# The casts of six blocks for the sums of their norms: from VectorE to casting DMAs on GpSimd's queue

**Profiler page.** How to read it: one execution, slowest core, us unless ns; L and a number is a source line. 1 busy time by engine, 2 the same in 40 slices (tenths; PEclk the granted TensorE clock), 3 DMA queues, 4 the chain that set the end, 5 groups by cost and what they waited for, 6 DMA issues and landing times.

```text
span 2162.7 us, 30845 instructions; the slowest of 8 cores (2153.8 to 2162.7 us)
## 1 busy us (share of the span) xinstructions
PE 1922.3 (89%) x10184; PEld 779.2 (36%) x10184; DVE 944.6 (44%) x1373; ACT 989.3 (46%) x1307; POOL 682.9 (32%) x765
## 2 busy tenths in 40 slices
PE   5899999988977877699999999888777999999994
PEld 3233333322322322244444444323223444444441
DVE  2555555544565677634212221245674341134213
ACT  0666666775356667463211121366674531222222
POOL 3334334331256667400000000276663011001101
PEclk9999999999978989799999999999998999999997
DMA  8141010101430110144544445310002448446942
GB/s 123 20 127 21 11 20 11 40 10 31 81 94 22 59 59 1 30 68 69 89 77 68 78 78 90 77 40 21 20 1 40 74 74 160 73 88 118 173 79 78
DMA packets 42873, 134.95 MB, mean 62 GB/s; under 512 B 5856, under 2 KB 10080, under 8 KB 40928
## 3 DMA queue, kind: packets, MB, share of 16 engines
q0 software_dynamic: 28496, 98.68, 27.3%
q1 hardware_dynamic: 14224, 34.30, 4.8%
HBM read 206.46 MB, written 16.78 MB: 103 GB/s over the span
## 4 chain that ended last, share of the span: by engine, by line
PE 75%; DVE 9%; issue 7%; ACT 4%; DMA 3%; POOL 2%; DVEq 0%; ACTq 0%; POOLq 0%
PE PS L877 14%; PE PS L865 13%; PE PS L866 13%; PE PS L728 5%; PE PS L670 4%; PE PS L771 4%; PE PS L706 3%; PE PS L790 2%; PE PS L777 2%; PE PS L676 2%; DMA HF<-xT 2%; PE PS L836 2%; PE PS L683 2%; PE PS L796 1%; DVE PS L1068 1%
## 5 line engine op out<-in xcount | busy, mean ns | idle before, releaser
L865 PE MATMUL PS<-HF,POOL 128*128 128x512 bf16 x1344 | 509.4, 379 | 2.3 <-DVE XT L1093 2.3
L866 PE MATMUL PS<-HF,POOL 128*128 128x512 bf16 x1344 | 508.7, 378 | 0.0
L1213 DVE SCALAR_TENSOR_TENSOR POOL<-PS,SMALL,POOL 128x512 bf16<-128x512 f32 (+1 forms) x176 | 132.1, 750 | 418.7 <-ACT POOL L1451 418.4
L1451 ACT ACTIVATE POOL<-PS,SMALL 128x512 f32<-128x512 f32 (+1 forms) x176 | 120.9, 687 | 400.0 <-PE PS L866 391.6
L877 PE MATMUL PS<-POOL 128*128 128x512 bf16 x1344 | 295.6, 379 | 2.6 <-DMA POOL<-w2P 2.6
L1275 ACT ACTIVATE SQT<-PS,DS 128x1024 bf16<-128x1024 f32 (+1 forms) x231 | 251.5, 1120 | 93.7 <-DVE PS L966 52.3
L1690 POOL DMA_DIRECT2D POOL<-w1P x88 | 47.0, 534 | 570.1 <-PE PS L866 517.2
L865 PEld LDWEIGHTS PS<-HF,POOL 128*128 128x128 bf16 x1344 | 130.2, 97 | 163.9 <-issue 3.7
L866 PEld LDWEIGHTS PS<-HF,POOL 128*128 128x128 bf16 x1344 | 130.9, 97 | 159.3
L877 PEld LDWEIGHTS PS<-POOL 128*128 128x128 bf16 x1344 | 129.2, 98 | 161.0 <-issue 9.4
L966 DVE TENSOR_TENSOR PS<-PS,RS 128x768 f32<-128x768 f32 (+1 forms) x120 | 130.2, 1085 | 116.5 <-PE PS L706 114.5
(11 more groups left out here) (165 smaller groups left out, 2669.7 us busy)
## 6 DMA issues: line engine op xcount, KB each, us to landing
POOL<-w1P POOLq DMA_DIRECT2D x88, 512.0 KB, 5.1
POOL<-w2P POOLq DMA_DIRECT2D x32, 704.0 KB, 6.5
XT<-xT SPq DMA_DIRECT2D x4, 2048.0 KB, 14.0
POOL<-CSH SPq DMA_DIRECT2D x16, 512.0 KB, 3.8
x1spill<-XT SPq DMA_DIRECT2D x4, 2048.0 KB, 9.1
XT<-x1spill POOLq DMA_DIRECT2D x16, 512.0 KB, 11.0
outT<-XT SPq DMA_DIRECT2D x8, 1024.0 KB, 5.7
POOL<-wqkD POOLq DMA_DIRECT2D x8, 512.0 KB, 5.3
```

Of the source, the lines that this page charges most:

```text
L865: e.matmul(a, w[:, c, 0, :], rhs, start=c == 0, stop=c == 7)
L866: mm = e.matmul(g, w[:, c, 1, :], rhs, start=c == 0, stop=c == 7)
L1213: e.scalar_tensor_tensor(k.MC[rows, kk, 512 * half:512 * half + 512], ffn_bank(k, th, i, 0)[0:aw], lnp(k, l, "b1a")[0:aw, kk:kk + 1], gelu ...
L1451: e.activation(gelu_slot(k, i)[0:aw], gate, AF.Gelu, bias=lnp(k, l, "b1g")[lo:lo + aw, i // 2:i // 2 + 1]).then_inc(*k.s.gelu.tick(l, th, i))
```

**Timings so far.**

| | us |
|---|---|
| time, median of 3 runs (2163.96 to 2164.45) | 2164.04 |
| profiled execution, its own time | 2164.23 |
| its span, slowest core | 2162.7 |
| PE busy (x10184) | 1922.3 |
| DVE busy (x1373) | 944.6 |
| ACT busy (x1307) | 989.3 |
| POOL busy (x765) | 682.9 |

**Computes.**

```python
def layernorm(x): return (x - mean(x)) / sqrt(var(x) + 1e-5)

# x: (8, 2048, 1024)
# 1. dense attention, 16 heads, causal, scores scaled by a relative factor
x = layernorm(x + attention(x, Wq, Wk, Wv, Wo, rel_emb) + bo)
# 2. two local layers inside a residual
y = x
for l in range(2):
    h = shift_token(y)                    # half of the channels from the token before
    q, k, v = split(h @ wqkv[l])          # 8 heads of 64
    q, k = rotary_xpos(l2norm(q) * qs, l2norm(k) * ks)
    y = y + local_attention(q, k, v, window=512) @ wo[l]
    h = layernorm(shift_token(y)) * lg + lb
    a, g = split(h @ w1[l] + b1[l])       # 2 x 2730
    y = y + (a * gelu(g)) @ w2[l] + b2[l]
return layernorm(x + y)
```

**Modification.** For every norm in the local layers but the first (("ln1", 1)) VectorE's eight casts are left out. In their place GpSimd issues, in the step of the former first cast, two DMAs of four rows each that read float32 from XT and write bfloat16 to HF. GpSimd waits ahead of them for the residual's last row of the block and, behind the first block, for the last normed row of the block before. TensorE's sums wait for the second DMA of the pair. Steps, squares, sums and applies keep their places.

```diff
@@ -157,7 +157,7 @@
     "ld_x", "ld_x0", "ld_x1", "ld_x2", "ld_x3", "ld_tbl", "ld_gx", "ld_mask", "ld_w0", "ld_w1", "ld_wvd", "ld_wod",
     "ld_wq", "ld_wk", "ld_wl", "ld_wv", "ld_wo", "ld_cq", "ld_ck", "ld_qs",
     "st_s0", "st_s1", "st_s2", "st_s3", "ld_acc0", "ld_acc1", "st_out", "ld_f0", "ld_f1", "ld_f2",
-    "ld_lnp")
+    "ld_lnp", "ld_cast")
 
 
 
@@ -373,6 +373,11 @@
     return (SoftNorm("ln1", 1, (-7, -7, -6, -6, -5, -5, -4, -4), -3, (0, 0, 1, 1, 2, 2, 3, 3)),
             steps("ln1", 2, 5, 13, 15), steps("ln1", 3, 24, 32, 34),
             steps(("il", 0), 0, 34, 43, 45), steps(("il", 0), 1, 54, 62, 64))
+
+
+def cast_by_dma(tag, t):
+
+    return (tag, t) != ("ln1", 1)
 
 
 def soft_before(l, tag, t):
@@ -791,7 +796,10 @@
                           start=p == 0, stop=p == 3)
     else:
         tag, t = g.i, g.b
-        e.wait_ge(*(k.s.lcast if g.kind == "sm" else k.s.lsq).at(tag, t, 7))
+        if g.kind == "sm" and cast_by_dma(tag, t):
+            e.wait_ge(*k.s.ld_cast.at(tag, t))
+        else:
+            e.wait_ge(*(k.s.lcast if g.kind == "sm" else k.s.lsq).at(tag, t, 7))
         for d in range(8):
             mm = e.matmul(out, v.ones, hf_block(k, t, d) if g.kind == "sm" else soft_square(k, tag, t, d),
                           start=d == 0, stop=d == 7)
@@ -1048,7 +1056,7 @@
             vector_local_inverse(k, e, v, l, n - 3)
         for norm in soft_norms(l):
             for d in range(8):
-                if norm.casts[d] == n:
+                if norm.casts[d] == n and not cast_by_dma(norm.tag, norm.t):
                     vector_soft_cast(k, e, norm.tag, norm.t, d)
                 if norm.applies[d] == n:
                     vector_soft_apply(k, e, v, l, norm.tag, norm.t, d)
@@ -1614,6 +1622,8 @@
             for d in range(1, 8, 2):
                 if norm.applies[d] == n:
                     gpsimd_soft_row(k, e, v, norm.tag, norm.t, d)
+            if norm.casts[0] == n and cast_by_dma(norm.tag, norm.t):
+                gpsimd_soft_cast(k, e, norm.tag, norm.t)
         if n >= 4 and LUNITS[n - 4].last:
             gpsimd_local_norm(k, e, v, l, n - 4)
         if n == 0:
@@ -1655,6 +1665,18 @@
         edge, mask, w = both_heads(a, lo, 128), (k.SMB[:, 2, :] if u.kind == "a" else v.C), 128
     e.tensor_tensor(edge, edge, mask.unsqueeze(1).to_broadcast([128, 2, w]),
                     op=ALU.mult).then_inc(*k.s.tri.tick("l", l, n))
+
+
+def gpsimd_soft_cast(k, e, tag, t):
+
+    if t > 0:
+        e.wait_ge(*k.s.hf.at(tag, t - 1, 7))
+    e.wait_ge(*(k.s.res.at("d", t, 7) if tag == "ln1" else k.s.res.at("l", tag[1], t, 7)))
+    for d in (0, 4):
+        off = 0 if tag[0] == "il" and d else 1
+        e.dma_start(out=k.HF[:, d:d + 4, 1 + 512 * t:513 + 512 * t],
+                    in_=k.XT[:, d:d + 4, off + 512 * t:off + 512 * t + 512]
+                    ).then_inc(*(k.s.ld_cast.tick(tag, t) if d else k.s.ld_cast.tick(tag, t, d)))
 
 
 def gpsimd_soft_row(k, e, v, tag, t, d):
```

**Predicted.** No engine is full in the local layers; TensorE, in fixed order, stands still until rows from VectorE, ScalarE or GpSimd arrive. 2164 - 11 (shorter waits) + 3 (DMA issues) = 2156 us, range 2146 to 2167 us.

**Outcome.** About level: a run takes 0.41% less time than it did.

The changed kernel took 2155.63 us against 2163.96 us before, a ratio of 0.9959 (95% interval 0.9947 to 0.9970): 8.3 us or 0.4% faster. Both kernels also had executions in which the cores of a die ran at a lower granted clock (2245 to 2452 us); the ratio leaves them out.

The account below looks back on a forecast made before the run.

Parts of the forecast that it names:

- the sums' waits: TensorE's sums of a norm wait for VectorE's last cast: 4.5 us in the first local layer, as much estimated in the second.
- its two parts: In the local layers: the sums' waits for the last cast, 9 us, and a tenth of 21 us of TensorE's other waits.
- the price of the DMAs: Twelve added transfers on GpSimd, 6 to 11 us of issue in all, charged 3 us because GpSimd idles before its masks.
- 9 us from the sums and a tenth of the other waits, 11 us in both layers: Local layers: sums' waits gained in full, a tenth of TensorE's 21 us waits for L1093 and L1072; 11 us together.
- Twelve issues of 0.5 to 0.9 us, charged 3 us because GpSimd idles: GpSimd's added DMA issues total 6 to 11 us; it idles 52.3 us before its masks for ScalarE, so 3 us charged.
- Landing is hidden: The DMAs' landing should cost nothing, since the sums come eight steps behind the issue; a neighbouring load lands in 18 to 39 us.

**Why the prediction was right, and where its parts were not.**

The forecast was 2156 us, the measured time 2155.63 us, faster by 8.3 us. The direction and the total were right, and so was the mechanism of the largest part of the gain, the sums' waits; the split of the gain over its two parts and the price of the DMAs were not. That the total came out within half a microsecond is luck: the errors cancel, and 2.9 us of the gain come from the granted clock, for which the forecast had no term.

In what follows a unit is one of the 72 steps of attention of a local layer; head and tail are the stretches of the layer before its first and behind its last unit.

**The main cause of the gain.** TensorE's sums of a norm in the second layer no longer wait for the last of eight casts in VectorE's order of work. Before the change these waits were 4.5 us in the first local layer's profile and 4.4 us in the second's; after it there are none. In the second layer nothing took their place, and the two units in which the sums stand became 2.32 and 2.33 us shorter, 4.65 us of the 8.3. When only the last four rows of each norm went to a DMA, these units still gained 2.32 and 2.31 us; when only the first four did, with the same number of casts off VectorE and the same issues on GpSimd, the sums waited 8.7 us for casts, against 9.2 before the change on the same core. One of the two units was then unchanged and the other 1.68 us longer, with a granted clock of 0.76 in it; on the core that had 1.00 there it took 5.50 us as before. So in these units it is the place of the last cast in VectorE's order that paid, not the amount of work taken away. Outside them this is not shown: with only the last four rows by DMA the second layer's units gained 2.73 us in all in place of 5.82, and the kernel 0.2% in place of 0.4%.

In the first layer most of the sums' wait only changed its reason. As medians of the eight cores the waits for casts were 4.7 us before and none after, those for a PSUM bank that VectorE had still to read 0.8 us before and 3.7 after.

**"9 us from the sums and a tenth of the other waits, 11 us in both layers."** With neither casts nor DMAs the units of the two layers were 6.84 and 5.91 us shorter, 12.75 us in all. The gross gain was thus a little under-sized, but its parts were not as forecast. The sums' waits for casts and banks fell by 2.8 us in the first layer (5.6 to 2.9) and 4.4 in the second, 7.2 in place of 9. The other 5.6 us, in place of 2.1, lie outside these waits: VectorE's relief, TensorE's shorter waits for its other work and the granted clock, which were not separated.

**"Twelve issues of 0.5 to 0.9 us, charged 3 us because GpSimd idles."** The size was right: 774 ns each, 9.3 us in all. The charge is the term that was mis-sized: against the kernel with no casts at all the first layer's units were 6.5 us longer (0.35 us gained in place of 6.84), the second's 0.1 us, 6.6 us together. The idle time of GpSimd (52.3 us ahead of its masks in the first layer) was a sum over many steps and said nothing of the step in which an issue falls. One pair did the larger part of the harm: 4.2 of the 6.5 us lie in units 59 and 61 behind it, and with the casts of the first layer's last norm left on VectorE, the 4.1 us lost in units 59 and 61 shrank to 0.4, and the units of that layer were 3.2 us shorter. The trace shows how: 1.54 us of issue in front of a mask, a run of GpSimd work without a gap behind it, and a VectorE instruction that takes 3.83 us beside that run in place of 0.69; TensorE waits 1.56 and 2.38 us, and its granted clock then falls to 0.52 over 7 us. Two cores of the kernel before had the lower clock there as well (0.70 over units 60 and 61).

The Trainium skill, page "SBUF — State Buffer", section "Who interferes with whom", says that a VectorE instruction with two inputs in SBUF contends with a GpSimd instruction that reads SBUF. Its section "Summary: rules for kernel authors" says that of two such instructions the one issued second blocks until the first is over. The stretched instruction has two SBUF inputs and began 0.1 us behind one of GpSimd's, which agrees; it ended only behind three of them, after 3.83 us, not behind one.

**"Landing is hidden."** Right: 4.9 to 12.5 us to landing, no wait of the sums for a DMA in the profile.

**What the forecast did not hold.** The units alone gained 0.35 + 5.82 = 6.2 us. Another 1.7 us is in the head of the second layer and 1.2 us in the tail of the first, where neither casts nor DMAs of the change lie. In 8 us of the head the granted clock was 0.79 before and 1.00 after, on core 0; on the one core where it was 0.81 after the change too, the head took 23.55 us as before. In the tail it was 0.63 before and 0.68 after on core 0, and in all six kernels tails of 22.4 to 22.8 us go with 0.62 or 0.63 and tails of 21.3 to 21.8 us with 0.66 to 0.68. So these 2.9 us are the clock's level at that moment. They are no chance of single cores: the head took 23.4 to 23.6 us on all cores of the kernel before and of the one that keeps the first layer's last norm on VectorE, and 21.9 us on all but two of the 32 cores of the four other kernels. So they come with the kernel, by a way that was not followed. The dense layer's 0.7 us the other way lies within the spread of its cores.

What stays open: about 1.2 us of the second layer's units outside the two named ones; how the change moves the stretches of lower clock; and why the same instructions of the second layer took 4.1 us longer, 1.65 of it in the head, when one norm of the first was kept on VectorE, so that the 3.2 us gained there did not show in the time.

**What to carry to other kernels.**

Ask of a piece of work on a side engine which consumer waits for its last part: here, moving that last part out of the engine's order kept the gain of the unit, and moving as much of an earlier part did not. Then look for the wait that ends next: in the first layer 4.7 us of waits for casts went and 2.9 us of waits for a bank came. The price of a DMA issue here was not its own 0.8 us, and it is not to be set against the engine's summed idle time; read it in the step where it falls, by what stands right behind it in that engine's order. A total that comes out right can hide two errors: cutting the trace at fixed events shows which stages moved, and which moved only with the granted clock.

**What the runs showed of the hardware.**

A VectorE instruction beside GpSimd work can take much longer than one GpSimd instruction lasts (1.0 to 1.3 us here). One of 0.69 us took 3.83 us; with only the last four rows of each norm by DMA a cast that takes 0.38 us at its shortest took 5.08 us, and an add of two SBUF rows 3.93 us, against 1.50 us without the DMAs. All three ran beside GpSimd instructions without a gap between them, behind the issue of a DMA. A casting DMA from SBUF to SBUF of 512 row pieces (2 KB read, 1 KB written each) held GpSimd for 752 to 799 ns, against 911 to 913 ns in the same kernel for the load of 1024 pieces from HBM: twice the pieces, from another source, for 1.2 times the issue.
